# Message layers of a graph network: tile rows staged ahead and copied by GpSimd, passes joined, first lists requested earlier

### What is the reference?

```python
h = relu(layernorm(x)) @ W_enc.T + b_enc
for l in range(2):
    m = concat([h[src], h[dst]], -1)          # 206,250 x 256
    m = relu(m @ msg_W1[l].T + msg_b1[l])
    m = m @ msg_W2[l].T + msg_b2[l]
    agg = segment_sum(m, dst, num_segments=6250)
    upd = concat([h, agg], -1) @ upd_W[l].T + upd_b[l]
    h = layer_norm(h + upd, ln_g[l], ln_b[l])
x = x + h @ W_out.T + b_out
# then three layers: h = (segment_sum(h[src], dst) / deg) @ Wl.T + bl + h @ Wr.T
```

### What does the change do?

In the message layers alone:

- A tile's rows are loaded from `rows_stacked` once a visit instead of twice, into one of two new buffers `stack_in`, ahead of the visit, and GpSimd copies them into each half of `cur` (`own_rows`) when the steps that read the half before are done.
- List loads in SyncE's order stand behind the release of their own buffer, no longer behind the release of a half of `cur`.
- The first lists of a layer are requested before the chunks of `rows_stacked` are stored. The chunks are stored without a wait between them, each with a semaphore of its own, and the first tile's rows are requested after the third chunk.
- The two passes are one sequence: the last visits of pass h=0 request and copy what the first visit of pass h=1 reads, and VectorE's separate start of the second pass is gone.
- Three of the four list buffers move to another part of the memory.
- In pass h=1 GpSimd's gather of far rows now follows the copy into half 1 of `cur`.

```diff
--- before.py
+++ after.py
@@ -264,8 +264,13 @@
         cur = carve([96, 2, RG, D], BF16)
         ovrows = carve([128, PARTS, D], BF16)
         curS = carve([128, 2, VISIT[1], RG], BF16)
+        carve = carver(arena[:, STAGE_WORDS:], arena_words - STAGE_WORDS)
+        slist = [[None, None], [None, None]]
+        for w, n in ((0, 0), (0, 1), (1, 0)):
+            slist[w][n] = carve([128, 2, 4 * RG * CELL], BF16)
         carve = carver(tabf[:, half:2 * half], half)
-        slist = [[carve([128, 2, 4 * RG * CELL], BF16) for _ in range(2)] for _ in range(2)]
+        slist[1][1] = carve([128, 2, 4 * RG * CELL], BF16)
+        stack_in = [carve([96, RG, D], BF16) for _ in range(2)]
 
         carve = carver(arena, arena_words)
         oneE = carve([128, RING, GROUP, 2, 126], BF16)
@@ -418,10 +423,11 @@
         o_fill = sem("sort_fill_counted")
         o_sum = sem("sort_fill_summed")
         o_flag = sem("sort_flag_ready")
-        f_stack = sem("cells_stack_stored")
+        f_stack = [sem(f"cells_stack_stored{c}") for c in range(NB_LOOPS)]
+        f_stk = [sem(f"cells_tile_rows_loaded{w}") for w in range(2)]
         f_table = sem("cells_source_rows_stored")
         f_list = [[sem(f"cells_slot_list_loaded{w}_{n}") for n in range(2)] for w in range(2)]
-        f_cur = [sem(f"cells_stack_loaded{n}") for n in range(2)]
+        f_cur = [sem(f"cells_tile_rows_copied{n}") for n in range(2)]
         f_own = sem("cells_tile_slots_copied")
         f_one = sem("cells_count_column_set")
         f_toN = sem("cells_node_onehots_ready")
@@ -830,20 +836,23 @@
         def part_sums(u, p, width):
             return psA[u][0:P, p * D:p * D + width].rearrange("p (o d) -> p o d", o=1)
 
-        def visit_base(kk, extra=0):
-
-            return LEAD + sum(NT * VISIT[q % 2] + extra for q in range(kk))
-
-        def visit_done(i, kk, pos, extra=0):
-
-            return i * VISIT[kk % 2] + (visit_base(kk, extra) + pos + 1)
-
-        def before_visit(i, kk, pos, extra=0):
+        def visit_base(kk):
+
+            return LEAD + sum(NT * VISIT[q % 2] for q in range(kk))
+
+        def ahead(kk, lead):
+
+            return {0: 0, 1: kk // 2, 2: 2 * kk, 3: 3 * (kk // 2)}[lead]
+
+        def visit_done(i, kk, pos, lead=0):
+
+            return i * VISIT[kk % 2] + (visit_base(kk) + ahead(kk, lead) + pos + 1)
+
+        def before_visit(i, kk, pos, lead=0):
 
             n = VISIT[kk % 2]
-            at, tile = pos % n, pos // n
-            back = n - 3 if at < 3 else 3 if at < 6 else n
-            return visit_done(i, kk, tile * n + at - back, extra)
+            at = pos % n
+            return visit_done(i, kk, pos - (n - 3 if at < 3 else 3 if at < 6 else n), lead)
 
         def part_of(at):
 
@@ -852,58 +861,91 @@
         def part_end(kk, half):
 
             return 2 if half == 0 else VISIT[kk % 2] - 1
+
+        def tiles_before(kk, with_spare):
+
+            return kk * NT + (kk // 2 if with_spare else 0)
 
         def part_sums(u, p, width):
             return psA[u][0:P, p * D:p * D + width].rearrange("p (o d) -> p o d", o=1)
 
         def cells_sp(sp, l):
+            def lists(kk, w, half, at, free):
+
+                sp.wait_ge(f_toN, free)
+                ks = HALVES[kk % 2]
+                k0, k1 = ks[3 * half], ks[part_end(kk, half)] + 1
+                for a, rows in ((0, 128), (1, 96)):
+                    sp.dma_start(slist[w][half][0:rows, a, 0:(k1 - k0) * RG * CELL], slots_dram[at, a, k0:k1, :]
+                                 .rearrange("o k e -> o (k e)").to_broadcast([rows, (k1 - k0) * RG * CELL])).then_inc(f_list[w][half], 16)
+
+            def stack(w, at, free):
+
+                sp.wait_ge(f_cur[1], free)
+                sp.dma_start(stack_in[w].rearrange("q g d -> q (g d)"), stack_dram[at].rearrange("o p i g d -> (o p i) (g d)")).then_inc(f_stk[w], 16)
+
+            for u in range(2):
+                sp.wait_ge(o_store[u], 16 + 16 * (NT // 2 + 2 * u))
+            for half in range(2):
+                lists(2 * l, 0, half, slice(1, 2), visit_base(2 * l) + ahead(2 * l, 3))
             for c in range(NB_LOOPS):
 
                 sp.wait_ge(s_tE, STAGE0[EDGE[l]] + (c + 1) * TB)
-                if l or c:
-                    sp.wait_ge(f_stack, 64 * (NB_LOOPS * l + c))
                 for g in range(RG):
                     n = min(GW, P - g * GW)
                     sp.dma_start(stack_dram[c * TB:(c + 1) * TB, :, 0:n, g, :].rearrange("t p i d -> i (t p) d"),
-                                 TAB[g * GW:g * GW + n, 1, c * TB:(c + 1) * TB].rearrange("i t p d -> i (t p) d")).then_inc(f_stack, 16)
-            for u in range(2):
-                sp.wait_ge(o_store[u], 16 + 16 * (NT // 2 + 2 * u))
-            sp.wait_ge(f_stack, 64 * NB_LOOPS * (l + 1))
+                                 TAB[g * GW:g * GW + n, 1, c * TB:(c + 1) * TB].rearrange("i t p d -> i (t p) d")).then_inc(f_stack[c], 16)
+                if c == 2:
+                    for stored in f_stack[0:2]:
+                        sp.wait_ge(stored, 64 * (l + 1))
+                    stack(0, slice(0, 1), 1 + tiles_before(2 * l, False))
+            for stored in f_stack[2:4]:
+                sp.wait_ge(stored, 64 * (l + 1))
 
             for h in range(2):
                 kk = 2 * l + h
                 n = VISIT[h]
 
-                def lists(w, half, at, free):
-
-                    sp.wait_ge(f_toN, free)
-                    k0 = HALVES[h][3 * half]
-                    k1 = HALVES[h][part_end(kk, half)] + 1
-                    for a, rows in ((0, 128), (1, 96)):
-                        sp.dma_start(slist[w][half][0:rows, a, 0:(k1 - k0) * RG * CELL], slots_dram[at, a, k0:k1, :]
-                                     .rearrange("o k e -> o (k e)").to_broadcast([rows, (k1 - k0) * RG * CELL])).then_inc(f_list[w][half], 16)
-
-                def stack(half, at, free):
-
-                    sp.wait_ge(f_gat, free)
-                    sp.dma_start(cur[:, half].rearrange("q g d -> q (g d)"), stack_dram[at].rearrange("o p i g d -> (o p i) (g d)")
-                                 ).then_inc(f_cur[half], 16)
+                def visit(i, w):
+
+                    for half in range(2):
+                        lists(kk, 1 - w, half, bass.ds(i * 2 + (w + 2), 1), i * (2 * n) + visit_done(w - 1, kk, part_end(kk, half), 3))
+                        if half == 0:
+                            stack(1 - w, bass.ds(i * 2 + (w + 1), 1), i * 2 + (1 + tiles_before(kk, False) + w))
+
+                def pair(i):
+                    for w in range(2):
+                        visit(i, w)
+                    if h == 0:
+                        rows_of_pair(bass.ds(i * 2, 2))
+
+                def rows_of_pair(both):
+                    sp.dma_start(table_dram[0].rearrange("(t p) d -> p t d", p=P)[:, both, :],
+                                 TAB[:, 0, both].rearrange("p t c d -> p t (c d)")).then_inc(f_table, 16)
+
+                if h:
+                    sp.wait_ge(f_toN, visit_done(NT - 1, kk - 1, 2, 3))
+                    with sp.Fori(0, NT // 2 - 1) as i:
+                        pair(i)
+                else:
+                    with sp.Fori(0, TB * (NB_LOOPS - 1) // 2 - 1) as i:
+                        pair(i)
+                    sp.wait_ge(f_stack[-1], 64 * (l + 1))
+                    with sp.Fori(TB * (NB_LOOPS - 1) // 2 - 1, NT // 2 - 1) as i:
+                        pair(i)
 
                 for half in range(2):
-                    lists(0, half, slice(1, 2), visit_base(kk, 3))
-                sp.wait_ge(f_gat, visit_base(kk, 2))
-                with sp.Fori(0, NT // 2) as i:
-                    for w in range(2):
-                        for half in range(2):
-                            end = part_end(kk, half)
-                            stack(half, bass.ds(i * 2 + w, 1), i * (2 * n) + visit_done(w - 1, kk, end, 2))
-                            lists(1 - w, half, bass.ds(i * 2 + (w + 2), 1), i * (2 * n) + visit_done(w - 1, kk, end, 3))
-                    if h == 0:
-                        both = bass.ds(i * 2, 2)
-                        sp.dma_start(table_dram[0].rearrange("(t p) d -> p t d", p=P)[:, both, :],
-                                     TAB[:, 0, both].rearrange("p t c d -> p t (c d)")).then_inc(f_table, 16)
-                stack(0, slice(NT - 1, NT), visit_done(NT - 1, kk, 2, 2))
-                sp.wait_ge(f_list[0][1], 32 * (kk + 1) * (NT // 2 + 1))
+                    lists(kk, 1, half, slice(NT, NT + 1), visit_done(NT - 3, kk, part_end(kk, half), 3))
+                    if half == 0:
+                        stack(1, slice(NT - 1, NT), 1 + tiles_before(kk, False) + NT - 2)
+                if h == 0:
+                    rows_of_pair(slice(NT - 2, NT))
+                    for half in range(2):
+                        lists(kk + 1, 0, half, slice(1, 2), visit_done(NT - 2, kk, part_end(kk, half), 3))
+                        if half == 0:
```

(90 more changed lines are left out.)

### What did one profiled run look like?

The page is one execution under the profiler, slowest core; times in us unless marked ns, Lnnn a source line. Parts: engine busy times, 40 slices in busy tenths (PEclk is TensorE's granted clock), DMA queues, the critical chain, the costliest instruction groups (busy, mean ns, idle before and its releaser), DMA issues.

```text
span 4387.0 us, 283020 instructions
## 1 busy us (share of the span) xinstructions
PE 3695.7 (84%) x110515; PEld 3226.4 (74%) x110515; DVE 3147.9 (72%) x10135; ACT 1949.2 (44%) x3725; POOL 722.4 (16%) x1709
## 2 busy tenths in 40 slices
PE   2777777679989999558998999956999998998997
PEld 1555555368878889428887889845888888997997
DVE  6999997756656666866665666688888875556555
ACT  0222222434434444334443444424666665555554
POOL 0111112100001111110000111112333231112221
PEclk9778777589999999759999999977999999999999
DMA  3000000167777787027776777703444438895984
GB/s 58 5 6 5 5 6 16 43 186 212 219 200 205 212 216 210 0 71 199 214 214 195 212 216 214 198 10 106 148 148 148 148 112 241 273 275 147 275 274 120
DMA packets 483680, 654.03 MB, mean 149 GB/s; under 512 B 147732, under 2 KB 324093, under 8 KB 483610
## 3 DMA queue, kind: packets, MB, share of 16 engines
q1 hardware_dynamic: 448741, 622.54, 48.8%
q0 software_dynamic: 9600, 19.68, 2.5%
q10 hardware_dynamic: 25269, 10.99, 1.0%
HBM read 537.51 MB, written 115.47 MB: 149 GB/s over the span
## 4 chain that ended last, share of the span: by engine, by line
PE 63%; DVE 15%; issue 10%; DMA 9%; DVEq 1%; ACT 1%; SPq 1%; ACTq 0%; POOLq 0%; POOL 0%
PE psum L968 19%; PE psum L1170 14%; PE psum L1157 9%; PE psum L972 6%; PE psum L986 6%; DMA arena<-rows_stacked 3%; PE psum L1137 3%; DMA rows_stacked<-tabf 3%; PE psum L1374 3%; DMA arena<-table_a,ovcur 2%; DVE arena L746 1%; DVE AGGf L739 1%; DVE Hf L1483 1%; PE psum L1145 1%; DVE AGGf L744 1%
## 5 line engine op out<-in xcount | busy, mean ns | idle before, releaser
L968 PE MATMUL psum<-tabf,arena 125*32 125x128 bf16 x60384 | 1396.1, 220 | 166.6 <-DMA arena<-rows_stacked 107.1
L968 PEld LDWEIGHTS psum<-tabf,arena 125*32 125x32 bf16 x60384 | 1210.8, 97 | 294.4 <-issue 195.5
L972 PE MATMUL psum<-arena 96*32 96x128 bf16 x20928 | 1257.8, 222 | 5.3 <-issue 5.3
L1006 ACT ACTIVATE arena<-psum 128x512 f32<-128x512 f32 x1300 | 779.9, 600 | 998.4 <-PE psum L972 998.4
L1022 DVE TENSOR_SCALAR arena<-tabf,row 125x512 bf16<-125x512 bf16 x1312 | 466.0, 355 | 593.6 <-PE psum L972 538.4
L972 PEld LDWEIGHTS psum<-arena 96*32 96x32 bf16 x20928 | 704.1, 96 | 7.3 <-issue 1.4
L1170 PE MATMUL psum<-tabr,cellr 125*125 125x256 f32 x5000 | 616.1, 283 | 34.2 <-DVE tabr L1613 34.2
L1170 PEld LDWEIGHTS psum<-tabr,cellr 125*125 125x125 f32 x5000 | 599.7, 187 | 34.6 <-issue 34.6
L986 PE MATMUL psum<-arena 128*32 128x129 f32 x10400 | 557.8, 278 | 3.4 <-issue 3.4
L1157 PE MATMUL psum<-tabf,arena 125*125 125x384 bf16 x2500 | 511.9, 327 | 0.0
L1088 ACT CAST cellr<-arena 125x630 fp32r<-125x630 bf16 x500 | 360.0, 720 | 255.2 <-PE psum L1170 236.9
(11 more groups left out here) (203 smaller groups left out, 4796.3 us busy)
## 6 DMA issues: line engine op xcount, KB each, us to landing
arena<-cells_kept SPq DMA_DIRECT2D x500, 315.0 KB, 3.8
tabf<-slots_turned SPq DMA_DIRECT2D x408, 384.0 KB, 5.1
tabf<-slots_turned SPq DMA_DIRECT2D x306, 288.0 KB, 5.0
cells_kept<-arena SPq DMA_DIRECT2D x625, 126.0 KB, 1.7
tabf<-slots_turned SPq DMA_DIRECT2D x102, 512.0 KB, 4.8
arena<-rows_stacked SPq DMA_DIRECT2D x404, 96.0 KB, 3.4
table_a<-tabf SPq DMA_DIRECT2D x50, 187.5 KB
rows_of_h<-Hf ACTq DMA_DIRECT2D x15, 560.0 KB
```

What stands on the lines that cost most here:

```text
L968: pe.matmul(psCell[b][q:q + GW, g * D:(g + 1) * D], fr, rows, start=g == 0 and p == 0, stop=False, tile_position=(0, q), skip_group_check= ...
L972: m = pe.matmul(psCell[b][q:q + GW, g * D:(g + 1) * D], toB[:, b, g * CELL + q:g * CELL + q + GW], cur[:, part_of(at), g, :], start=g == 0 ...
L1006: act.activation(msgs[:, SLOT[pos], :, 0:D], psCell[SLOT[pos]].rearrange("p (c d) -> p c d", d=D), ACT.Relu).then_inc(f_msg, 1)
```

### What were the times without the change?

| what | value |
|---|---|
| time, median of 3 runs | 4370.54 us (4367.15 to 4376.27) |
| the profiled execution: its own time | 4388.74 us |
| the profiled execution: span | 4387.0 us |
| mean granted TensorE clock | 0.913 |
| TensorE matmul (PE) busy | 3695.7 us, 84% |
| TensorE weight load (PEld) busy | 3226.4 us, 74% |
| VectorE (DVE) busy | 3147.9 us, 72% |
| ScalarE (ACT) busy | 1949.2 us, 44% |
| GpSimd (POOL) busy | 722.4 us, 16% |
| moved by DMA | 654.03 MB, mean 149 GB/s |
| L968, matmuls that gather rows | 1396.1 us in 60,384, mean 220 ns |
| chain that ended last: PE / DVE / DMA | 63% / 15% / 9% |

### Did it help?

The edit saved 2.7% of the run time.

| | before | after |
|---|---|---|
| median of the runs | 4373.41 us (4367.15 to 4379.35, 4 runs) | 4256.08 us (4253.18 to 4257.47, 4 runs) |
| span of the profiled execution | 4387.0 us | 4253.4 us |
| mean granted TensorE clock | 0.913 | 0.916 |

The ratio after to before is 0.9731 with a 95% interval from 0.9714 to 0.9748: 117 us faster.

What follows compares the result with a forecast made beforehand. The prediction took TensorE to bound the two message layers. Its terms summed as 30 + 32 + 31 - 20 = 73 us won, shaded to 80 us for less lost clock: 4290 us, range 4240 to 4345 us.

Steps and rivals of the forecast that it cites:

- The term of the first passes: Inside the first passes, a load ahead and a copy hide TensorE's 17.3 and 13.6 us of row-load waits: 31 us won.
- The term of the second passes: Inside the second passes, GpSimd's copy ahead of the far-row gather is charged 0.2 us over 100 visits: 20 us lost.
- The start of a layer: At each layer's start, early requests let the first visit run: 15 us a layer, 30 us won.
- Joining the passes: Between the passes, chaining leaves 5 of the 21 us lost at a change: 32 us won over two layers.
- The strongest way to the other side: In the second passes, copies held up beside VectorE delay every far gather 1.5 us: up to 150 us, about 4430 us.

### Why was the prediction right in the sum and wrong in its terms?

The time was forecast at 4290 us, 80 us faster, with a range from 4240 to 4345; it came to 4256 us, 117 us faster. Direction and range held. Of the four terms that were added up one was nearly right, one too low by a third or more, one too high, and one had the wrong sign; that the sum stayed in the range is in part luck, as the range was wide and the errors partly cancelled.

**The main cause: rows loaded ahead and copied on the chip.** With the tile rows loaded straight into `cur` again, and the early list requests, the joined passes and the stores without waits kept, the kernel took 4331.7 us instead of 4256.1, so this part carries 73 to 76 of the 117 us. It includes an earlier first gather, as the rows of a layer's first tile can then be requested ahead too. Where both kernels start a layer in the old way, one with nothing but the passes joined (4366.3 us, 0.9955 of the kernel before) and one with all of the change but the new start (4295.5 us, 0.9814), they lie 62 us apart by these ratios, and the request order of the lists has little part in that: putting it back cost 0 us with the row buffers and 4 to 5 us without them. The parts measured one at a time overlap and don't add up to the whole. Before, a half of `cur` could be requested only when its last reader was done, and it was needed three steps later, under 4 us, while the load took 3.4 us and its issue stood in SyncE's queue. Now DRAM is out of that path, and between release and use there is one GpSimd copy of 0.67 us.

**The term of the first passes had the right mechanism and was too small.** The forecast took 31 us from the waits that name the row load, 17.3 and 13.6 us. The rates give 56 us: 55.6 matmuls a microsecond before, 60.4 after in layer one, 55.5 and 59.3 in layer two. With the old start put back the two first passes took 375.7 and 376.0 us, against 399.5 and 399.2 us before: 47 us. So the term was worth 47 to 56 us, and the named wait is a lower bound. In 920 to 1280 us of before TensorE was idle for 23.7 us, of which 21.4 us had a named wait, with 4.1 us of it put down to VectorE, whose 0/1 matrices are late because the gathers before them are; and each matmul counted as 16.8 ns of busy time against 16.5 after. What should have been read was the count of matmuls in a stretch, which the forecast itself had used for the change of passes.

**The term of the second passes had the wrong sign.** The forecast charged 20 us because the copy comes ahead of the far gather. The copy costs what was estimated, 0.67 us against 0.65. But the gather, which had landed 6.0 us after its issue, now lands after 4.2, and 21.7 us of waiting for it in TensorE's two queues fell to 0.2 us. The second passes became 28 us shorter by their rates. Neither of the two suspected reasons, late list loads or more bytes, brought the waits back alone: with the list loads late again TensorE waited 1.6 us for far rows, with 96 KB more a visit 1.7 us; with direct row loads and early lists 0.7 us; with direct row loads and late lists 23.4 us. The landings go with the waits: 6.1 us with direct row loads and late lists, 4.9 with direct row loads and early lists, 4.2 and 4.6 in the other two. The slow landings stand where a row load is issued 1.2 us and a list load of 896 KB 0.65 us ahead of the gather; beside the same row load a list load of 672 KB, 0.1 to 0.7 us ahead, left TensorE 0.7 us of waiting. Whether the list load would do it without the row load is not shown, as with the row buffers the late list load came 1.6 us ahead of the gather.

These waits are worth less than they look, though: bringing 23 us of them back moved the time by 4 us, which the intervals don't separate from nothing; the two profiled executions lie 13 us apart. So the far rows explain the sign of the term and a part of the gain. The row buffers bring a third of it: without them, all else kept, the second passes of layer one ran at 57.1 matmuls a microsecond, against 55.9 before and 58.0 after, and the two second passes took 8 us more. The rest comes with the other parts of the change; with the passes joined and nothing else, 15,865 matmuls stand from 1350 to 1630 us, where the kernel before has 15,586 and the kernel after 16,229, and why is open.

**The start of a layer was nearly right, and for the reason given.** The forecast was 30 us for two layers, because the second visit's lists queue behind the stores of the rows. With the old start put back the kernel took 4295.5 us, so the new one is worth 36 to 39 us. The first gather comes 26 and 29 us earlier, and then TensorE stands still again: in layer one its second wait of 9.4 us is for the second tile's rows. Their load stands in SyncE's order behind a list load whose issue, right behind the last chunk's stores, took 11.9 us (start, us, what; from the chain that ended last):

```profile
870.34 11.94 SPq L879
882.47 0.35 SPq L879
883.07 4.14 DMA tabf<-rows_stacked
```

These are TensorE's busy time and clock in steps of 5 us of the kernel after:

```profile
870.00:875.00 5.00, 4.62 (x202) 0.63 0.35 76
875.00:880.00 5.00, 2.62 (x152) 1.00 0.10 21
880.00:885.00 5.00, 0.00 (x0) 0.90 0.44 113
885.00:890.00 5.00, 1.57 (x53) 0.50 1.03 292
890.00:895.00 5.00, 2.52 (x87) 0.50 1.05 284
895.00:900.00 5.00, 3.79 (x124) 0.50 0.32 114
900.00:905.00 5.00, 5.00 (x298) 0.90 0.49 139
```

After the standstill at 880 us the granted clock is 0.50, that is 1.2 of 2.4 GHz, for three steps, and full speed returns only after 900 us. What holds the lists is the stores of the chunks. In the kernel before, GB/s in 40 equal parts of 794 to 870 us:

```profile
GB/s 66 154 174 18 18 18 18 18 18 8 124 153 118 18 18 18 18 18 18 39 154 176 35 18 18 18 18 18 11 108 146 139 18 18 18 18 18 18 26 154
```

Each chunk moves at about 150 GB/s for some 5 us and then at 18 GB/s for 10 to 12 us. A chunk is four stores, of 32, 32, 32 and 29 partitions. The Trainium skill, page "DMA: Bandwidth & Descriptors", section "Why a DMA increments its semaphore by 16 and not by 1", says that such a DMA is split over the largest number of engines up to 16 that divides the slowest dimension of both its sides. By that rule 29 rows go to a single engine. The trace agrees: the store of 29 partitions moves 217.5 KB, which is 12 us at 18 GB/s, and in the kernel after, in each of the first four chunks, 49 of the 50 raises of the chunk's semaphore come within 6 us of its first store, and the last one follows 12 us after them. No run here changed the split. That dropping the waits between chunks brought little has another reason: each chunk waits for its ten tiles of the table, and these are ready 18 us apart, so the five chunks were issued at 794.2, 812.5, 830.6, 848.8 and 866.9 us before and at 794.0, 812.3, 830.1, 848.3 and 866.2 us after.

**Joining the passes was overrated.** The forecast was 32 us for two layers. Joined alone, with the rest of the kernel as before, the passes gave 17 to 20 us. The step that failed is that 5 of the 21 us lost at a change would be left: TensorE still loses some 11 us at the change in layer one, and the trace names no engine for it. These are the kernel after's waits of TensorE from 1248 to 1276 us, and the instruction fetches among the DMA queues from 1248 to 1273 us:

```profile
PE psum L1035 <- issue: 4.7, 2, 3.8
PE psum L1039 <- issue: 3.9, 1, 3.9
```

```profile
q8 instruction: 4, 0.07, 1.0%
q14 instruction: 1, 0.01, 0.1%
```

From 920 to 1240 us neither instruction queue moves a packet; here they move five, while 8.6 us pass in waits that nothing else explains, and the granted clock falls to 0.71 and 0.69 in two of the 5 us steps. The Trainium skill, page "Runtime: NRT & Kernel Launch", section "Instruction fetch mechanics", says that a taken branch to code outside the fetched window stalls until its page has come by DMA. The second pass is a loop of its own, with its own code, and the trace agrees in time and place; no run here put both passes into one loop, so the cause is read from the trace alone.

**What the copy does beside VectorE.** It cost VectorE time, and the trace shows no cost to the kernel: from 910 to 1240 us TensorE has no wait for VectorE. The 0/1 matrix of 96x512 elements takes 417 to 448 ns in the kernel after, 344 ns before and 344 ns again with the copies taken out. The groups of the kernel after, for lists in either place, and then that of the run with the rows straight into `cur`:

```profile
L1091 DVE TENSOR_SCALAR arena<-arena,row 96x512 bf16<-96x512 bf16 x956 | 398.7, 417 | 0.0
...
L1091 DVE TENSOR_SCALAR arena<-tabf,row 96x512 bf16<-96x512 bf16 x350 | 156.8, 448 | 0.0
```

```profile
L1088 DVE TENSOR_SCALAR arena<-arena,row 96x512 bf16<-96x512 bf16 x956 | 328.7, 344 | 0.0
```

The Trainium skill, page "SBUF — State Buffer", section "SBUF: two separate sides", says that GpSimd and certain operations of VectorE share one pair of ports as an exclusive lock and that the later of the two waits. The trace agrees in part: the operation is slower by 21% to 30% on average where the copies run, and its neighbour of 125x512 elements isn't (355 before, 349 to 350 ns after). The strongest way to the other side, copies held up until the far gathers come 1.5 us later, did not happen: a copy took 0.67 us.

### What carries over to other kernels?

Where a buffer is refilled from DRAM in the few microseconds between its last reader and its next one, load ahead into a buffer of its own and copy it on the chip by an engine with time to spare: here rows loaded ahead and a copy of 0.67 us were worth 62 us with the old start of a layer and 73 to 76 us with the new one. Price a recurring wait by the work done in a steady stretch, matmuls a microsecond, against a stretch that doesn't have it; the waits that a trace names showed 31 us of a gain of 47 to 56 us, and in another place showed 23 us that were worth 4 by the medians. Where a term of a stage is to be sized, put the other stages back in both kernels: one part taken out alone also moved the start of a layer. Where a sequence is started earlier, follow what the second round needs, for there the lead is given back, together with the clock.

### What did the runs show of the hardware that was not expected?

- An issue of a DMA can itself be held. In the kernel after, the issue of the row load at 833.9 us took 12.3 us and the first of two list loads at 870.3 us 11.9 us, each issued right behind the four stores of a chunk while the chunks before had landed; the usual issue of the same loads takes 0.34 and 0.4 us. With the rows straight into `cur` and the same stores, the list load behind the last chunk was held for 11.8 us. Where the first loads were requested only after the last chunk had landed, their issues took 0.34 to 0.43 us. That the ring of the one engine that serves the store of 29 partitions was full is a reading, not shown.

```profile
L885 SPq DMA_DIRECT2D tabf<-rows_stacked x200: 331/336/12284, 833.9 to 2669.8; - x100
```

- The landing of an indirect gather of 128 rows depends on what is issued just ahead of it more than on the bytes moved in all: 4.2 us at 210 GB/s, 4.6 us with 96 KB more a visit, 4.9 us with a row load 1.2 us and a list load of 672 KB 0.1 to 0.7 us ahead of it, and 6.0 to 6.1 us with the same row load and a list load of 896 KB 0.65 us ahead.
- 96 KB more a visit, 200 times, cost 4 us by the medians, which the intervals don't separate from nothing, though in the first pass of layer one they took the busy share of the DMA engines from 74% to 84%.
